# Constant-tile products on TensorE at stage borders, and mask with minimum in one VectorE instruction

**Profile.** How to read it: one execution, slowest core, us unless ns; L and a number is a source line. 1 busy time by engine, 2 the same in 40 slices (tenths; PEclk the granted TensorE clock), 3 DMA queues, 4 the chain that set the end, 5 groups by cost and what they waited for, 6 DMA issues and landing times. The chain is left out here.

```text
span 1151.8 us, 16765 instructions
## 1 busy us (share of the span) xinstructions
PE 1049.9 (91%) x5404; PEld 818.1 (71%) x5404; DVE 708.6 (62%) x1575; ACT 527.5 (46%) x1373; POOL 504.4 (44%) x588
## 2 busy tenths in 40 slices
PE   7789999999889997899999997888998998988995
PEld 3468888888654443677777775667887887877784
DVE  3588585855378874577787556755267276284434
ACT  3225555556457664222222333564465554554324
POOL 1345343434311001247777773668178187294000
PEclk9989999999869997999999998989999999999998
DMA  7000000000250000544342202000000003000001
GB/s 252 1 1 1 2 1 1 1 1 1 68 220 1 2 1 19 131 109 114 96 105 65 55 19 74 1 1 1 1 1 1 1 1 111 1 3 1 1 1 37
DMA packets 37454, 43.24 MB, mean 38 GB/s; under 512 B 20372, under 2 KB 31573, under 8 KB 36727
## 3 DMA queue, kind: packets, MB, share of 16 engines
q1 hardware_dynamic: 37368, 42.16, 12.2%
HBM read 40.98 MB, written 1.18 MB: 37 GB/s over the span
## 5 line engine op out<-in xcount | busy, mean ns | idle before, releaser
L711 POOL TENSOR_SCALAR L_prob<-L_prob,L_rinv 128x128 f32<-128x128 f32 (+1 forms) x256 | 109.1, 439 | 178.7 <-DVE L_rinv L606 177.8
L462 ACT ACTIVATE L_prob<-psum,L_nmx 128x128 f32<-128x128 f32 (+1 forms) x256 | 105.0, 419 | 33.5 <-DVE L_nmx L602 33.2
L278 PE MATMUL psum<-w_hi,L_xh 128*128 128x512 f32 x192 | 91.4, 476 | 15.3 <-DVE L_xl L529 7.7
L1107 ACT ACTIVATE M_silu<-psum 128x512 f32<-128x512 f32 x52 | 31.1, 598 | 160.6 <-PE psum L1078 160.6
L1126 POOL TENSOR_TENSOR M_silu_w<-M_silu,M_spread 128x512 f32<-128x512 f32 x48 | 66.6, 1388 | 65.1 <-issue 35.9
L706 POOL TENSOR_TENSOR L_q_rot<-L_t_cos,L_t_sin 128x512 f32<-128x512 f32 x40 | 51.2, 1280 | 97.8 <-DVEq L578 97.8
L504 ACT ACTIVATE L_probT<-psum 128x384 f32<-128x384 f32 x128 | 62.4, 488 | 51.4 <-PE psum L340 49.1
L942 ACT ACTIVATE X_probT<-psum 128x512 f32<-128x512 f32 x128 | 68.1, 602 | 35.6 <-PE psum L905 35.2
L956 DVE TENSOR_REDUCE X_mx<-psum 128x4 f32<-128x1024 f32 x64 | 75.8, 1218 | 11.9 <-PE psum L901 11.9
L350 PE MATMUL psum<-L_probT,L_V 128*128 128x256 f32 x256 | 77.4, 384 | 3.4 <-DVE L_outT L664 3.4
L278 PE MATMUL psum<-w_lo,L_xh 128*128 128x512 f32 x192 | 80.0, 417 | 0.0
(11 more groups left out here) (317 smaller groups left out, 2876.8 us busy)
## 6 DMA issues: line engine op xcount, KB each, us to landing
M_spread<-comb_rows SPq DMA_DIRECT2D x16, 384.0 KB, 3.6
wA<-in_L_attn_w_qkv SPq DMA_DIRECT2D x4, 1280.0 KB, 10.8
M_spread<-comb_rows SPq DMA_DIRECT2D x16, 256.0 KB, 5.2
raw_g<-in_L_ffn_wg SPq DMA_DIRECT2D x16, 192.0 KB, 3.2
raw_u<-in_L_ffn_wu SPq DMA_DIRECT2D x16, 192.0 KB, 3.7
raw_d<-in_L_ffn_wd SPq DMA_DIRECT2D x8, 384.0 KB, 5.2
ffn_raw<-in_L_ffn_W SPq DMA_DIRECT2D x3, 1024.0 KB, 7.4
wA<-in_L_attn_Wq SPq DMA_DIRECT2D x4, 512.0 KB, 7.6
```

The lines of the kernel that those rows point to most:

```text
L278: m = pe.matmul(b_proj[u % 2][:, :], x[:, kc, i * P:(i + 1) * P], ww, start=(kc == 0 and z == 0), stop=(kc == KC - 1 and z == 2))
L462: m = act.activation(prob[:, n % NPROB, c0:c1], b_score[n % 2][:, c0:c1], ACT.Exp, bias=nmx[:, n % 4, i:i + 1], scale=-1.0, accum_out=rsum ...
L711: m = pool.tensor_scalar(prob[:, n % NPROB, c0:c1], prob[:, n % NPROB, c0:c1], rinv[:, n % 4, i:i + 1], 1.0, ALU.mult, ALU.mult)
```

**Starting point.**

- time, median of 3 runs: 1152.33 us (1152.1 to 1157.81)
- time of the profiled execution: 1153.63 us
- span of the profile: 1151.8 us
- mean granted clock of TensorE: 0.958
- PE busy (matmul): 1049.9 us, 91%
- DVE (VectorE) busy: 708.6 us, 62%
- ACT (ScalarE) busy: 527.5 us, 46%
- POOL (GpSimd) busy: 504.4 us, 44%

**Reference program.**

```python
x = _layernorm(x + _L0_attn_ref(x, ...))          # 16 query heads, 4 key heads of 128, causal
x = _layernorm(x + _L0_xattn_ref(x, ctx, ctx))    # 32 query heads of 8, softmax, no mask
x = _layernorm(x + _L0_ffn_ref(x, ...))           # 32 experts, top 6, and a shared one
x = _layernorm(x + _L1_attn_ref(x, ...))          # causal, gated by a sigmoid
x = _layernorm(x + _L1_xattn_ref(ctx, x, ...))    # graph product with a sparse matrix
x = _layernorm(x + _L1_ffn_ref(x, ...))           # silu(x W1) * (x W3), Hadamard, W2

# the attention of both layers, per head
scores = jnp.einsum('bhqd,bhkd->bhqk', q, k) * scale
scores = jnp.where(causal, scores, -jnp.inf)
out = jnp.einsum('bhqk,bhkd->bhqd', jax.nn.softmax(scores, axis=-1), v)
```

**Modification.** A tile of ones, `filler`, is written once. `keep_busy` issues n products of it, 128 weights by 512 columns in bf16, into a bank that nobody reads at that point. Calls stand at the start and the end of stages, in the first projection of layer 1 and in the first items of the cross attention; 110 products are issued in all. The mask constant becomes 256 columns wide, the second half zeros. The mask's product on TensorE in layer 1 and its separate addition on VectorE in layer 0 go; in both layers each of the two minima becomes an instruction that adds the mask, writes the masked scores back and takes the minimum.

```diff
--- before.py
+++ after.py
@@ -62,6 +62,12 @@
 
 class Common:
     pass
+
+
+def keep_busy(pe, cm, to, n):
+
+    for _ in range(n):
+        pe.matmul(to, cm.filler[:, 0:P], cm.filler[:, :], start=True, stop=True)
 
 
 def attention_stage(nc, layer, cm, w, inputs):
@@ -324,11 +330,8 @@
 
                     pe.matmul(ps[:, 0:P], QT[:, par, h, 0:P], KT[:, par, j, P:T], start=True, stop=False,
                               skip_group_check=True)
-                    m = pe.matmul(ps[:, P:3 * P], QT[:, par, h, P:T], KT[:, par, j, :], start=False, stop=not gated,
+                    m = pe.matmul(ps[:, P:3 * P], QT[:, par, h, P:T], KT[:, par, j, :], start=False, stop=True,
                                   skip_group_check=True)
-                    if gated:
-                        m = pe.matmul(ps[:, 0:2 * P], identb[:, :], bcast(maskb[:, :], 2), start=False, stop=True,
-                                      skip_group_check=True)
                     m.then_inc(scored, 1)
 
                 def turn_prob(n):
@@ -366,7 +369,13 @@
 
                 w.wait_x(pe)
                 turn(0)
+                if gated:
+                    keep_busy(pe, cm, b_pT, 5)
                 for k in range(NSTEP):
+                    if gated and k == 3:
+                        keep_busy(pe, cm, b_pT, 8)
+                    if gated and k >= NU:
+                        keep_busy(pe, cm, b_pT, 4)
                     project(0, k)
                     for m in first_gates(k):
                         gates(m)
@@ -394,6 +403,7 @@
                         output(n - LAG - 2)
                     if gated and LAST <= n < NH:
                         dense.tensor(pe, n - LAST, proj_read)
+                keep_busy(pe, cm, b_pT, 5 if gated else 10)
 
             @block.scalar
             def _(act):
@@ -594,12 +604,10 @@
                     dve.wait_ge(scored, n + 1)
                     if n >= 4:
                         dve.wait_ge(exp_done, n - 3)
-                    if not gated:
-                        diagonal = ps[:, 0:2 * P].rearrange("p (i s) -> p i s", i=TPB)
-                        v = vown.up(dve.tensor_tensor(diagonal, diagonal, bcast(maskb[:, :], TPB), ALU.add))
-                        dve.wait_ge(vown.sem, v)
-                    dve.tensor_reduce(nmx[:, n % 4, 0:1], ps[:, 0:P], AX, ALU.min)
-                    dve.tensor_reduce(nmx[:, n % 4, 1:2], ps[:, P:3 * P], AX, ALU.min).then_inc(max_ready, 1)
+                    for i, (c0, c1) in enumerate(((0, P), (P, 3 * P))):
+                        m = dve.tensor_tensor_reduce(ps[:, c0:c1], ps[:, c0:c1], maskb[:, 0:c1 - c0], 1.0, 3e38, ALU.add,
+                                                     ALU.min, nmx[:, n % 4, i:i + 1])
+                    m.then_inc(max_ready, 1)
 
                 def inverse(n):
                     dve.wait_ge(exp_done, n + 1)
@@ -920,6 +928,12 @@
                                                  outT[:, u % 2, g * T + i * P:g * T + (i + 1) * P], ident[:, :])
                     if kind in ring_of:
                         m.then_inc(filled(item), 1)
+                    if item == ("queries", 0, 1):
+                        keep_busy(pe, cm, acc, 3)
+                    elif kind == "maxima" and u < 2:
+                        keep_busy(pe, cm, acc, 2 - u)
+                pe.wait_ge(outT_ready, 2 * NUNIT)
+                keep_busy(pe, cm, acc, 18)
 
             @block.scalar
             def _(act):
@@ -1334,6 +1348,7 @@
             def _(pe):
                 for ht in range(2):
                     turn_x(pe, X, bank, ident, x_turned, ht)
+                keep_busy(pe, cm, bank[7], 5)
 
                 pe.wait_ge(gate_ready, 2)
                 pe.wait_ge(xl_ready, 4)
@@ -1377,6 +1392,7 @@
                             un.turn_back(pe, b, bank[4 + b], ident)
                 for b in range(2, B):
                     un.turn_back(pe, b, bank[b - 2], ident)
+                keep_busy(pe, cm, bank[6], 11)
 
             @block.scalar
             def _(act):
@@ -1820,6 +1836,7 @@
             @block.tensor
             def _(pe):
                 turn_x(pe, X, xbank, ident, x_turned, 0)
+                keep_busy(pe, cm, bank[4], 9)
                 pe.wait_ge(xl_ready, 2)
                 for n in range(NU + un.DLAG):
                     if n == SECOND:
@@ -1979,8 +1996,9 @@
         cm.X = X = sb("X", [P, NT, C])
         cm.ident = sb("ident", [P, P])
         cm.identb = sb("identb", [P, P], BF16)
-        cm.maskb = sb("maskb", [P, P], BF16)
+        cm.maskb = sb("maskb", [P, 2 * P], BF16)
         cm.headmask = sb("headmask", [P, 4])
+        cm.filler = sb("filler", [P, 512], BF16)
         cm.psum = ctx.enter_context(nc.psum_tensor("psum", [P, 8, 512], F32))
         cm.bank = [cm.psum[:, i, :] for i in range(8)]
         x_loaded = sem("x_loaded")
@@ -2104,6 +2122,7 @@
 
                 @block.gpsimd
                 def _(pool):
+                    pool.memset(cm.filler[:, :], 1.0)
                     pool.memset(ones1[:, :], 1.0).then_inc(ones_ready, 1)
                     pool.memset(kstack[:, :, :], 0.0).then_inc(stack_clear, 1)
                     pool.memset(vstack[:, :, :, :], 0.0).then_inc(stack_clear, 1)
@@ -2239,7 +2258,7 @@
 def constants():
     bf = np.dtype("bfloat16")
     k = {"c_ident": np.eye(P, dtype=np.float32), "c_identb": np.eye(P, dtype=np.float32).astype(bf),
-         "c_maskb": np.triu(np.full((P, P), MASKED, np.float32), 1).astype(bf)}
+         "c_maskb": np.hstack([np.triu(np.full((P, P), MASKED, np.float32), 1), np.zeros((P, P))]).astype(bf)}
     had = np.ones((1, 1), np.float32)
     while len(had) < P:
         had = np.block([[had, had], [had, -had]])
```

**Effect.** The edit saved 0.77% of the run time.

The changed kernel took 1145.41 us (median of 6 runs, 1143.99 to 1148.23), the kernel before in the same comparison 1153.23 us (6 runs). The ratio estimated from the single runs is 0.9923, with a 95% interval of 0.9899 to 0.9948: 8.9 us less, between 6 and 12 us. The two medians lie 7.8 us apart, so the gain is 8 to 9 us. The profiled execution took 1144.22 us, its span is 1142.4 us and its mean granted clock 0.982.

The account below looks back on a forecast made before the run. TensorE, busy 91% of the span, was taken to bound nearly the whole program. 6 us (mask, layer 1) + 1 (mask, layer 0) + 8 (clock) = 15 us less, giving 1137 us, range 1127 to 1148 us.

Parts of the forecast that it names:

- the two main mechanisms: On TensorE: work that leaves it, and stretches in which it works at the lower of its two clock levels.
- the clock: Fillers at stage borders and starts: full clock would give back 13 us in all, of which 8 us were kept.
- four places: First cross units 4 to 5 us, layer 1's attention start 3, its first projection's end 2 to 3, other borders 3.
- this deduction: 13 us for full clock cut to 8: fillers fit waits partly, some waits end on VectorE, clock drops may come later.
- The cross attention's start: First cross units: full clock on TensorE would give back 4 to 5 us.
- The mask's products: Layer 1: 64 products of 0.115 us on TensorE's path go, estimated at 7 us, of which 6 us were taken off.
- The fused instructions should cost about what the minima did: VectorE: new instructions cost about the same as the minima; dropping layer 0's addition gives 0 to 2 us.
- Layer 1's first projection: Full clock would give back 3 us at the start of layer 1's attention, 2 to 3 us at this projection's end.
- The first step: Start of layer 1's attention: TensorE wholly busy at a low clock, so full clock would give back 3 us.
- The other borders: Stage borders besides the cross attention's start and layer 1's first projection: full clock would give back 3 us.

**Why the prediction was right.**

The kernel was forecast at 1137 us (1127 to 1148) and faster by over 0.5% with 0.84; it took 1145.41 us, 0.9923 of before. The direction, the two main mechanisms and the range held, with the time near the range's upper end. The size did not: 15 us were expected and 8.9 came (7.8 by the medians). Of the 15, 8 were for the clock, 6 for the mask in layer 1 and 1 for the mask in layer 0. The 8 were what was kept of 13 us at four places: one of them paid, one paid and mostly lost it again, and two did not pay. That the time still fell into the range is in part owed to this deduction, which was a guess.

**Main cause of the gain: the clock at the start of the cross attention, and the mask's products that left TensorE in layer 1.** With only the 37 fillers before and in the first cross items the kernel took 1147.95 us, ratio 0.9953 (0.994 to 0.9966); with only the new mask instruction 1149.81 us, ratio 0.997 (0.9957 to 0.9983); with these two and none of the other 73 fillers 1147.18 us, ratio 0.9932, beside 0.9923 (0.9899 to 0.9948) for the whole change.

**The cross attention's start: predicted 4 to 5 us, held.** In the five traces of kernels with fillers there, the changed one among them, the stage took 140.78, 142.11, 139.85, 142.76 and 144.63 us, mean 142.0; in the three without them 147.30, 147.21 and 145.24, mean 146.6. That is 4.6 us, though the two groups nearly touch. The windows of the stage's first 40 us show the way it works, the kernel before first:

```profile
305.00:345.00 40.00, 31.77 (x182) 20.39 (x184) 27.44 (x33) 17.83 (x36) 7.38 (x16) 0.66 0.60 206
```

and after:

```profile
305.00:345.00 40.00, 36.63 (x259) 19.51 (x260) 33.23 (x39) 22.11 (x45) 7.38 (x16) 1.00 0.60 207
```

At a clock of 0.66 VectorE (third pair) was busy 27.4 us; at 1.00 it was busy 33.2 us in the same time, with 25 of its maxima instead of 21. What VectorE waited for in 307 to 345 us says the same (engine, what, released by whom: us in total, times, longest), before:

```profile
DVE X_mx L956 <- PE psum L901: 8.9, 6, 2.4
```

after:

```profile
DVE X_mx L970 <- PE psum L909: 3.6, 5, 1.4
```

TensorE was what its consumer waited for, so a faster TensorE moved the stage, and the 37 fillers together cost less than they gave; which of them were needed was not tried. The Trainium skill's page "TensorE: Matmul & The Clock Gate", section "What's actually happening", says that the clock gate's default is the throttled state and that activity releases it. The trace agrees: in the kernel before the clock lay at 0.50 behind the wait of 2.42 us at this border, with TensorE busy 60 to 70% from 310 to 325 us, and in the changed kernel it stayed at 1.00.

**The mask's products: predicted 6 us in layer 1, measured 3.9.** This term was mis-sized because it took nearly all of TensorE's saving for time, and VectorE's longer work in exchange for nothing. The loop over heads of layer 1, before (the columns as in the windows above; below, TensorE's longest waits there):

```profile
748.70:1061.50 312.80, 291.17 (x1590) 245.45 (x1588) 168.43 (x423) 163.91 (x503) 186.69 (x238) 0.97 0.03 11
...
PE psum L289 <- POOL L_q_rot L704: 10.4, 9, 2.3
```

and with the new mask instruction alone:

```profile
750.00:1058.90 308.90, 284.59 (x1526) 241.82 (x1525) 176.40 (x551) 165.15 (x504) 186.19 (x238) 0.97 0.03 12
...
PE psum L294 <- POOL L_q_rot L711: 11.5, 10, 2.5
...
PE psum L342 <- POOL L_prob L718: 1.1, 4, 0.6
```

TensorE worked 6.6 us less, 0.103 us for each of 64 heads, close to the 7 us that were estimated. 3.9 us reached the end. The rest turned into waits: 1.1 us more for GpSimd's rotated queries and 0.8 us more for its probabilities (0.3 us before), and differences of under a microsecond each elsewhere. The prediction had read TensorE as hardly waiting in this loop and overlooked that its steps of projection wait for GpSimd. A part may be owed to VectorE's new instruction. In the changed kernel with the mask left out of layer 1 and the plain minima back on VectorE the loop took 307.05 us instead of 308.82, 5.8 us less than before the change. That is one execution, and the whole time showed no gain (1146.15 us, ratio 0.9945), so the 1.8 us are indicated and not proven.

**"The fused instructions should cost about what the minima did", 0 to 2 us in layer 0: held, nearly.** In layer 1 VectorE was busy 176.40 us in the loop instead of 168.43, 0.12 us more per head, which is small but, as just said, perhaps not free. In layer 0 the separate addition went, VectorE works about 0.35 us less per head, and 0.6 us came of it: 272.90 us against 273.47 for the stage. With fillers behind this stage the difference is alike: 273.66 us with the new mask and 274.08 with the old.

**Layer 1's first projection: predicted 3 us at its start and 2 to 3 at its end, measured 0.2 at its start, and 3 at its end that were mostly lost again.** The first step failed. The window was read as "TensorE wholly busy at a low clock, so the clock costs time"; but the stage waits for others. Before, over 52 us:

```profile
699.00:751.00 52.00, 43.42 (x184) 33.19 (x185) 37.63 (x56) 27.21 (x57) 29.53 (x25) 0.89 0.09 36
```

after:

```profile
693.00:745.00 52.00, 43.33 (x202) 31.85 (x204) 38.40 (x59) 29.12 (x61) 29.51 (x25) 1.00 0.09 37
```

Clock 0.89 or 1.00, the way from the stage's first product to the first scores took 51.68 and 51.50 us. With the mask as before and all fillers but those of the cross attention's start, 73 of them, the kernel took 1154.75 us, ratio 1.0007 (0.9991 to 1.0024).

The end of the projection went otherwise. The 12 products behind it, at 0.43 us apart before and 0.23 with fillers, end 4 us earlier, counted from the start of the loop over heads; at the fifth head the lead is still 3 us (its first minimum starts 22.5 us behind the loop's start before, 19.5 with all fillers and the old mask, 19.6 with the 73). By the last head it is 0.9 and 2.7 us: in both traces the clock also fell at about 880 us, where it had not before, and from the 25th to the 29th head the lead shrank from 2.9 to 1.2 us and from 4.2 to 2.7. Another 1.05 us goes to the five fillers behind the loop, as shown below. What is left is a loop of 312.92 us with all fillers and 311.17 with the 73, against 312.82 and 312.93 in the two traces that have the old mask and no fillers there.

**The other borders: predicted 3 us, measured a loss.** The dense block took 90.25, 90.47, 90.24 and 90.43 us without its fillers and 91.01, 91.12, 92.06 and 91.19 with them, 1.0 us longer in the mean. The timeline of TensorE in the changed kernel shows a part of it (start us, duration us):

```profile
1052.29 2.11 PE L70 MATMUL psum<-filler 128*128 128x512 bf16 x9
...
1060.08 0.40 PE L1092 MATMUL psum<-D_xh,dense_up_l_u 128*128 128x512 f32 x1
1062.64 0.50 PE L1092 MATMUL psum<-D_xh,dense_up_h_g 128*128 128x512 f32 x1 [2.16 <-ACT D_silu L1121]
...
1063.28 0.63 PE L1092 MATMUL psum<-D_xh,dense_up_l_g 128*128 128x512 f32 x1
```

The first 24 products run at full clock and then wait 2.16 us for ScalarE's activation. That activation, before:

```profile
1072.15 1.09 ACT L1107 ACTIVATE D_silu<-psum 128x512 f32<-128x512 f32 x2
```

after:

```profile
1061.99 1.08 ACT L1121 ACTIVATE D_silu<-psum 128x512 f32<-128x512 f32 x2
```

It starts 10.60 us behind the stage's first product in both kernels, since it hangs on a chain of layer normalisations on VectorE and ScalarE. So the early products gained nothing. In this trace the low clock (products of 0.63 us) then met the next ones, which do set the end: the drop was not avoided but moved from behind the chain's shadow into the path. That is not the whole cause. In the traces with the fillers alone and with the 73 the same wait stands (2.15 us with the 73), the clock stayed at 1.00 over the block's first 20 us, and the 271st of its 288 products of 512 columns starts 70.95 and 70.96 us behind the block's start, as before the change (70.96). There the loss came later: from 74 to 84 us behind the start the clock was 0.66 instead of 0.83, and the last product starts at 80.9 instead of 80.2 us. Why the clock fell for longer there is open.

At the end of attention 0 the fillers themselves set the border (the changed kernel):

```profile
304.89 2.10 PE L70 MATMUL psum<-filler 128*128 128x512 bf16 x9
307.96 0.41 PE L896 MATMUL psum<-ident,sig 128*128 128x128 f32 x2 [0.96 <-PEq L1982]
```

They end at 306.99 us, VectorE's last addition (timeline of VectorE, below) at 306.29, and the next stage begins 0.97 us after the later of the two. The stage took 274.08 and 274.12 us with fillers and the old mask, 273.47 and 273.44 without fillers: 0.65 us lost, which the cross attention's gain pays for.

```profile
305.60 0.69 DVE L639 TENSOR_TENSOR X<-X,brow 128x512 f32<-128x512 f32 x1
```

Two more borders lose in the same way, and more. At the end of attention of layer 1 TensorE ends last even without fillers. Before:

```profile
1058.40 1.89 PE L363 MATMUL psum<-P_wo,L_outT 128*128 128x256 f32 x8
1061.55 1.06 PE L1150 MATMUL psum<-ident,X 128*128 128x128 f32 x8 [1.26 <-PEq L1965]
```

after:

```profile
1047.18 1.89 PE L366 MATMUL psum<-P_wo,L_outT 128*128 128x256 f32 x8
1049.12 1.03 PE L70 MATMUL psum<-filler 128*128 128x512 bf16 x4
1051.39 1.06 PE L1164 MATMUL psum<-ident,X 128*128 128x128 f32 x8 [1.24 <-PEq L1982]
```

From the end of the stage's own last product to the next stage it was 1.26 us and is 2.31. Behind the experts, where VectorE ended last before and the fillers now outlast it, it was 2.43 us and is 3.65. Both figures come back within 0.02 us in all eight traces, by whether the fillers stand there. At the end of the cross attention, where TensorE waits 4.54 us for others in any case, the 18 fillers cost nothing. So of the 73 fillers those behind the experts lose 1.2 us, those behind layer 1's attention 1.05 us, and the dense block about 1.0 us. Against that stand the loop over heads and the start of the experts, whose first product with expert weights starts 8.4 us behind the stage's start in the four traces with fillers, 9.0 us in the kernel before and 11.0 us in the three others without. Losses of 3.2 us and gains of about that size fit a kernel that the 73 together do not change.

**What stays open.** The fillers in all places, with the old mask, gave 0.9977 (0.9961 to 0.9992), those of the cross attention's start alone 0.9953 (0.994 to 0.9966), the rest alone 1.0007 (0.9991 to 1.0024). The product of the last two, 0.996, lies at the edge of the first one's interval. Whether the other 73 cost 1 or 2 us or nothing in sum isn't settled. No kernel was run that keeps them where they gain and leaves them out behind the experts and behind layer 1's attention. The cross attention differs from one execution to the next by up to 4 us with the same code: between 410 and 445 us the clock falls in each of the eight traces, at other moments and for other lengths. The late drops were not treated in any run.

**What to carry to other kernels.**

A low clock of TensorE costs time only where its consumers wait for it: before placing filler products, look at who waits for whom in that stretch, not at TensorE's busy share beside the clock. Filler products belong into waits that nobody else's chain has to cover, and in a number that ends before the engine which sets the border; where a stage begins with a chain on other engines, a faster start only makes the next wait longer. Work taken off the busiest engine counts in full only as long as the second engine in the loop isn't the pace; here 3.9 of 6.6 us. And durations in a profile are not costs where records overlap: read from one start to the next.

**What the runs showed of the hardware.**

- The mean granted clock does not tell the time. With the 73 fillers outside of the cross attention's start it rose from 0.960 to 0.968 and the time did not move (ratio 1.0007); with the mask and the cross attention's start it was also 0.968, at a ratio of 0.9932.
- `tensor_tensor_reduce` on VectorE is two instructions here: for 128 columns from PSUM 297 ns and a read of 141 ns, against 289 ns for the plain minimum, and for 256 columns 465 + 141 against 414 ns. The read of the first starts together with the pass of the second (both at 153.27 us), so a head's pair took 0.74 us from its first start to its last end, the two plain minima 0.62 us, and an addition with the two minima 1.09 us (medians of 64 heads).
- Filler products delay the next stage by their own length where TensorE ends last (five of them, 1.26 to 2.31 us), by what they outlast the other engines where it does not (eleven, 2.43 to 3.65 us), and not at all where TensorE waits 4.54 us in any case (18).
- A product of 512 columns follows the one before it after 0.23 us at full clock and 0.43 us at half, and the filler in bf16 after 0.22 us (9 in 2.11 us, of which 0.38 us are the last one's).
